# A graph kernel on one core: four bands of coordinates in one distance product, and the second group projected in the opening

**Profile.** One profiled execution on the slowest core, in us unless ns is written; L12 is line 12 of the kernel. 1 busy time (PEld: TensorE's weight loads), 2 busy tenths in 40 slices (PEclk: granted clock), 3 DMA queues, 4 the chain that ended last, 5 costly groups with the idle time before them and its releaser, 6 DMA issues.

```text
span 613.6 us, 14920 instructions
## 1 busy us (share of the span) xinstructions
PE 568.9 (93%) x4922; PEld 510.4 (83%) x4922; DVE 427.9 (70%) x984; ACT 472.5 (77%) x1534; POOL 452.7 (74%) x322
## 2 busy tenths in 40 slices
PE   3486689999999999999999999999999999999994
PEld 2365588989989898989899898989899898989792
DVE  3582567868686877878686868778685868586524
ACT  2376396978789796979788896969797888969431
POOL 6938277887979797978879797979888797963140
PEclk9855699999999999999999999999999999999998
DMA  6919172654628192735537291827355371900000
GB/s 195 220 37 220 38 192 52 175 103 128 134 95 179 34 215 60 182 75 164 105 121 142 78 196 34 208 66 177 81 154 106 124 131 61 198 19 19 1 20 17
DMA packets 51532, 69.85 MB, mean 114 GB/s; under 512 B 4537, under 2 KB 38992, under 8 KB 47280
## 3 DMA queue, kind: packets, MB, share of 16 engines
q1 hardware_dynamic: 51504, 69.50, 46.9%
HBM read 48.32 MB, written 20.97 MB: 113 GB/s over the span
## 4 chain that ended last, share of the span: by engine, by line
PE 85%; ACT 6%; DVE 3%; SPq 2%; issue 2%; DMA 1%; POOL 0%; DVEq 0%; ACTq 0%
PE ps L1056 17%; PE ps_t L1103 9%; PE ps_s L1115 5%; PE ps L1066 5%; PE ps_s L1014 4%; PE ps_s L1261 3%; ACT prob L539 3%; PE ps_s L1228 3%; PE ps L1069 2%; PE ps_t L1027 2%; PE ps_s L982 2%; PE ps L1201 2%; PE ps L1161 2%; PE ps L1181 2%; PE ps_s L1123 2%; PE ps_s L1125 2%
## 5 line engine op out<-in xcount | busy, mean ns | idle before, releaser
L539 ACT ACTIVATE prob<-prob,minus_max 128x128 f32<-128x128 f32 x512 | 198.0, 393 | 47.7 <-DVE minus_max L782 47.7
L416 POOL TENSOR_TENSOR prob<-prob,neg 128x1024 f32<-128x1024 f32 x64 | 152.8, 2388 | 5.0
L412 POOL TENSOR_TENSOR prob<-adj_t,we 128x1024 f32<-128x1024 f32 x64 | 121.4, 1897 | 31.0 <-PE ps_t L1103 26.3
L539 ACT ACTIVATION_READ_ACCUMULATOR prob<-prob,minus_max 128x1 f32 x512 | 98.6, 192 | 0.0
L782 DVE TENSOR_REDUCE minus_max<-prob 128x8 f32<-128x1024 f32 x64 | 77.9, 1217 | 1.6
L1103 PE MATMUL ps_t<-ident,prob 128*128 128x128 f32 x512 | 71.6, 285 | 0.6 <-ACT probT L551 0.6
L551 ACT ACTIVATE probT<-ps_t 128x512 f32<-128x512 f32 x128 | 68.7, 590 | 0.9 <-PE ps_t L1103 0.5
L1103 PEld LDWEIGHTS ps_t<-ident,prob 128*128 128x128 f32 x512 | 58.4, 145 | 6.7 <-issue 3.6
L737 DVE TENSOR_TENSOR prob<-ps_s,prob 128x1024 f32<-128x1024 f32 x48 | 57.6, 1200 | 0.1
L469 POOL TENSOR_TENSOR rstd<-ve,minus_half 128x4 f32<-128x4 f32 x16 | 16.3, 1018 | 46.0 <-DVE ve L895 46.0
L789 DVE RECIPROCAL rden<-sums 128x8 f32<-128x8 f32 x64 | 12.7, 198 | 52.4 <-ACT prob L539 52.4
(11 more groups left out here) (200 smaller groups left out, 1680.8 us busy)
## 6 DMA issues: line engine op xcount, KB each, us to landing
Q<-qk_dram SPq DMA_DIRECT2D x64, 256.0 KB, 4.5
qk_dram<-q_split SPq DMA_DIRECT2D x16, 512.0 KB, 2.8
qk_dram<-k_split SPq DMA_DIRECT2D x16, 512.0 KB, 3.5
K<-qk_dram SPq DMA_DIRECT2D x32, 256.0 KB, 7.5
K<-qk_dram SPq DMA_DIRECT2D x64, 128.0 KB, 7.9
xt<-in_x_dram SPq DMA_DIRECT2D x16, 256.0 KB, 4.8
adj_t<-in_adj_dram SPq DMA_DIRECT2D x16, 256.0 KB, 2.7
xr<-in_x_dram SPq DMA_DIRECT2D x16, 256.0 KB, 2.8
```

The lines of the kernel that those rows point to most:

```text
L412: gp.tensor_tensor(prob[:, b], adj_t[:, parity, b].unsqueeze(1).broadcast_to([P, H, P]), we[:, :].unsqueeze(2).broadcast_to([P, H, P]), AL ...
L416: gp.tensor_tensor(prob[:, b], prob[:, b], neg[:, b].unsqueeze(1).broadcast_to([P, H, P]), ALU.add).then_inc(edge_made, 1)
L539: last = nc.scalar.activation(prob[:, b, h], prob[:, b, h], ACT.Exp, bias=minus_max[:, b, h:h + 1], accum_out=sums[:, b, h:h + 1])
```

**Old kernel.**

| what | us |
|---|---|
| median of three runs | 612.61 |
| profiled execution, its own time | 615.35 |
| span of that execution | 613.6 |
| TensorE matmul busy, whole span | 568.9 (93%) |
| ScalarE / GpSimd / VectorE busy, whole span | 472.5 / 452.7 / 427.9 |
| one step in the loop: first score matmuls of a group at 300.56 and of the next at 334.43 | 33.87 |
| first transposes of the adjacency in step 1, start | 67.91 |
| ScalarE, both writes of `U` in one step | 1.36 |

**Reference program.**

```python
h = relu(layernorm(x))
x = x + attention(h, edge=adj, mask=adj)          # 8 heads of 16, softmax over the neighbours
h = relu(layernorm(x))
# second layer, on h:
x_conv = relu(bn2(conv17(relu(bn1(conv1(h))))) + h)
s    = h @ w_se.T + b_se                          # three coordinates for each node
sq   = sum(s * s, axis=-1)
dist = sq[:, :, None] + sq[:, None, :] - 2 * (s @ s^T)
A    = exp(-dist) * adj
msg  = relu(h @ w_msg.T + b_msg)
x_nmp = A @ msg
gi, gh = concat(x_conv, x_nmp) @ w_ih.T + b_ih, h @ w_hh.T + b_hh
r, z = sigmoid(gi_r + gh_r), sigmoid(gi_z + gh_z)
x = x + (1 - z) * tanh(gi_n + r * gh_n) + z * h
```

**Change tried.** In each step:

- the coordinates become four float32 matmuls with 32 columns of weights each, one for each graph, into four bands of 32 rows (`ps_s3`, 128x128). The rows of a band hold eight copies of the three coordinates;
- ScalarE's two activations over 3x512 become one over 128x128 (`coord_scaled`), later in its sequence;
- VectorE forms s, its square, and the rounded part and rest of the square with four operations over 128x128, then `U` with one and the block-diagonal `V` with four over 32x128, between `row_max(t, 3)` and `denominator(t, 2)`. The two DMAs from `U` to `V` go;
- the distance product becomes one matmul of 512 columns in the split type (`F32R`), and moves from the even taps to behind `pair_taps(0, 3)`. The exponential, `AT` and `ps_nmp` move back with it, the last to behind the first scores of the next group.

In the opening:

- group 1 is transposed and projected in step -1, between the first batches of weights, where only the 11 blocks that are no taps are transposed. The 25 blocks of taps and tap pairs are transposed in step 0, in seven batches, split by VectorE alone (a copy and a subtraction);
- the tap pairs are summed by GpSimd rather than by VectorE; `conv2_w` is loaded after the first stacks of Q and K, and the small vectors are loaded from ScalarE's queue;
- the first scores and the first half of the exponentials of group 1 no longer wait for the end of step 0.

```diff
# TensorE
+                if starting:
+                    hidden(0)
+                    project(0, 0)
+                    project(1, 0)
+                    setup(2, 4)
+                    values(0)
+                    hidden(1)
+                    setup(4, 5)
+                    project(0, 1)
+                    project(1, 1)
+                    setup(5, FIRST_TAPS)
+                elif not opening:
                     values(t)
                     hidden(p)
                 scores(t, 1, q)
-                if opening:
-                    pe.wait_ge(su_done, SU)
-                    hidden(p)
...
-                    product(ps_s3, W(W_S), h2T, h2_lo_made, l).then_inc(s_full, 1)
...
+                if has(l):
+                    groups(pe, h1_made, l)
+                    for b in range(G):
+                        last = mm(ps_s3[BAND * b:BAND * b + BAND, :], w_full[:, W_S, 0:BAND],
+                                  h2[:, 1 - q, b * P:(b + 1) * P], start=True, stop=True)
+                    last.then_inc(s_full, 1)
                 odd_taps()
                 scores(t, 2, q)
                 scores(t, 3, q)
+                if opening:
+                    setup(FIRST_TAPS, FIRST_TAPS + 2)
                 flip(0)
-                if opening:
-                    project(0, p)
-                    project(1, p)
                 even_taps(0, 5)
-                if has(l):
-                    groups(pe, odd_taken, l)
-                    count(pe, v_rows, l * 32 + 32)
-                    for b in range(G):
-                        last = mm(ps_dist[:, b * P:(b + 1) * P], U[:, b], V[:, b], start=True, stop=True)
-                    last.then_inc(dist_full, 1)
                 flip(1)
...
                 flip(2)
-                (the four message products stood here)
+                if opening:
+                    setup(FIRST_TAPS + 2, FIRST_TAPS + 4)
                 pair_taps(0, 3)
+                if has(l):
+                    groups(pe, uv_made, l)
+                    mm(ps_dist, U[:, :], V[:, :, :].rearrange("p b n -> p (b n)"), start=True, stop=True
+                       ).then_inc(dist_full, 1)
                 flip(3)
...
                 pair_taps(3, 5)
+                if opening:
+                    setup(FIRST_TAPS + 4, SU)
                 weigh(2)
                 weigh(3)
-                if isinstance(t, int) and t == -1:
-                    setup(2, 4)
-                    values(0)
-                    setup(4, SU)
-                if not opening:
-                    scores(p, 0, 1 - q)
+                scores(p, 0, 1 - q)
+                (the four message products stand here)
                 pair_taps(5, EVEN_TAPS)
# ScalarE
-                    for row, f in ((0, ACT.Identity), (32, ACT.Square)):
-                        last = nc.scalar.activation(U[row:row + 3, :, :].rearrange("p b n -> p (b n)"),
-                                                    ps_s3[row:row + 3, :], f, bias=se_bias[row:row + 3, :])
...
                 exp(t, 1)
+                if has(l):
+                    groups(act, s_full, l)
+                    groups(act, odd_taken, l)
+                    groups(act, coord_split, l - 1)
+                    nc.scalar.activation(coord_scaled[:, :], ps_s3, ACT.Identity, bias=pick[:, 6:7], scale=pick[:, 4:5]
+                                         ).then_inc(coord_made, 1)
# VectorE
+                    even_sums()
+                    if has(l):
+                        groups(dve, coord_made, l)
+                        groups(dve, odd_taken, l)
+                        V_.scalar_tensor_tensor(ps_coord, ps_s3, se_bias[:, :], coord_scaled[:, :], ALU.add, ALU.mult)
+                        V_.scalar_tensor_tensor(coord_hi[:, :], ps_s3, se_bias[:, :], coord_scaled[:, :],
+                                                ALU.add, ALU.mult).then_inc(coord_split, 1)
+                        groups(dve, coord_split, l)
+                        V_.tensor_scalar(ps_u, ps_coord, kind[:, 1:2], pick[:, 2:3], ALU.mult, ALU.add)
+                        V_.tensor_scalar(ps_v_side, ps_coord, kind[:, 4:5], pick[:, 3:4], ALU.mult, ALU.add
+                                         ).then_inc(coord_picked, 1)
+                        groups(dve, coord_picked, l)
+                        groups(dve, dist_full, l - 1)
+                        V_.scalar_tensor_tensor(U[:, :], coord_hi[:, :].bitcast(F32), pick[:, 0:1], ps_u, ALU.mult, ALU.add)
+                        for b in range(G):
+                            rows = slice(BAND * b, BAND * b + BAND)
+                            last = V_.scalar_tensor_tensor(V[rows, b], coord_hi[rows, :].bitcast(F32), pick[rows, 1:2],
+                                                           ps_v_side[rows, :], ALU.mult, ALU.add)
+                        last.then_inc(uv_made, 1)
                     denominator(t, 2)
...
                 denominator(t, 3)
+                if opening:
+                    setup(FIRST_TAPS + 4, SU)
+                    pick_rows()
...
-                if not opening:
-                    add_edge(p, 0)
-                    row_max(p, 0)
+                add_edge(p, 0)
+                row_max(p, 0)
...
-                if opening:
-                    add_edge(p, 0)
-                    row_max(p, 0)
# GpSimd, step -1, behind the edges of group 0
+                        gp.wait_ge(ld_c2, 16)
+                        gp.tensor_tensor(pair_n[:, :, :], c2_n[:, :, 1:TAPS - 1:2], c2_n[:, :, 2:TAPS:2], ALU.add
+                                         ).then_inc(pairs_summed, 1)
```

More of the change, by code:

```diff
@@ L49 @@
 EVEN_TAPS, ODD_TAPS = TAPS // 2 + 1, TAPS // 2
-W_V, W_O, W_MSG = range(3)
-(W_C1, W_IR0, W_IR1, W_IZ0, W_IZ1, W_IN0, W_IN1, W_S, W_HR, W_HZ, W_HN, W_TAP) = range(12)
+W_V, W_O, W_MSG, W_S = range(4)
+(W_C1, W_IR0, W_IR1, W_IZ0, W_IZ1, W_IN0, W_IN1, W_HR, W_HZ, W_HN, W_TAP) = range(11)
+COORDS = 3
+COPIES = 8
+BAND = P // G
 W_PAIR = W_TAP + TAPS
@@ L185, in build @@
         ps_qk = bank[1], bank[0]
-        ps_adjT, ps_s3, ps_v = bank[4], bank[4], bank[5]
+        ps_adjT, ps_v = bank[4], bank[5]
+        ps_coord, ps_u, ps_v_side, ps_s3 = (bank[7][:, i * P:(i + 1) * P] for i in range(4))
         ps_r, ps_gin = bank[0], bank[1]
@@ L295, in build @@
         for k in range(1, EVEN_TAPS):
-            block_src[W_PAIR + k - 1] = c2_n[:, :, 2 * k]
-        batches = [range(b, min(b + 4, BLOCKS)) for b in range(0, BLOCKS, 4)]
-        LD_VEC = 14
+            block_src[W_PAIR + k - 1] = pair_n[:, :, k - 1]
+        batches = [range(b, min(b + 4, end)) for start, end in ((0, W_TAP), (W_TAP, W_PAIR), (W_PAIR, BLOCKS))
+                   for b in range(start, end, 4)]
+        LD_VEC = 15
         SU = 4 + len(batches)
-        FIRST_PAIRS = 4 + W_PAIR // 4
+        FIRST_TAPS = 4 + -(-W_TAP // 4)
+        FIRST_PAIRS = FIRST_TAPS + -(-TAPS // 4)
         ps_setup = bank[6], bank[7]
@@ L315, in _ @@
                 sp.dma_start(n, w).then_inc(ld_w1, 16)
+            sp.wait_ge(zeros_made, 1)
+            sp.dma_start(se_n[0:COPIES * COORDS, :],
+                         w_se.unsqueeze(0).to_broadcast([COPIES, COORDS, P])).then_inc(ld_w1, 16)
             sp.dma_start(xt[:, 1], x_g[1]).then_inc(x_in[1], 16)
-            sp.wait_ge(zeros_made, 1)
             sp.dma_start(ih_n, w_ih.rearrange("(g o) c -> o g c", o=P)).then_inc(ld_w2, 16)
             sp.dma_start(hh_n, w_hh.rearrange("(g o) c -> o g c", o=P)).then_inc(ld_w2, 16)
[L320 to L330, removed]
-            def step(t, q):
-                if has(t) and has(t + 2):
+            def step(t, q):
+                starting = isinstance(t, int) and t == -1
+                opening = isinstance(t, int) and t == 0
+                if starting:
+                    groups(sp, xn1_made, 0)
+                    sp.dma_start(xt[:, 0], x_g[2]).then_inc(x_in[0], 16)
+                if has(t) and has(t + 2) and not opening:
                     groups(sp, xn1_made, t)
                     sp.dma_start(xt[:, q], x_g[t + 2]).then_inc(x_in[q], 16)
-                if has(t):
+                if has(t) and not opening:
                     groups(sp, x2_made, t - 1)
                     sp.dma_start(xr[:, :, :], x_g[t]).then_inc(xr_in, 16)
-                if has(t + 1) and not (isinstance(t, int) and t == -1):
+                if has(t + 1) and not starting and not opening:
                     groups(sp, adjT_full, t - 1)
@@ L567, in step @@
                                          ).then_inc(adjT_made, 1)
-                if not opening:
+                if not starting and not opening:
                     hidden(p)
-                if isinstance(t, int) and t == 1:
-                    exp(t, 0)
                 if has(l):
@@ L627, in step @@
                 copy_probT(3)
+                if has(l):
+                    groups(act, dist_full, l)
+                    groups(act, AT_made, l - 1)
```

(90 more changed lines are left out.)

158 lines of the change are left out of this document (85 added, 73 removed).

**Forecast.** The prediction took TensorE, never idle over 150 us, to bound the loop. 16 groups gain 16 us and the opening about 6: 612.6 - 16 - 6 = 590.6, so 591 us, range 583 to 602.

**Effect.** Change in run time: +2.8%.

The changed kernel takes 629.63 us (median of four runs, 628.0 to 629.8) against 612.49 us before: the ratio is 1.0281, 95% interval 1.0261 to 1.0302. It is 17.1 us slower; 591 was forecast.

A forecast was written before the change was run, and what follows sets the result against it.

The forecast's parts named there:

- What leaves TensorE's sequence leaves the time: In the loop: TensorE, never idle over 150 us, is the bound, so removed TensorE work shortens each step, perhaps 1.0 us.
- The sizes of the removed and added products: TensorE, each step: 0.70 and 0.89 us go, about 0.28 and 0.23 come, a gain of 1.08 us.
- the sentence on how the change could be slower: Late in each step: VectorE's chain and what follows stall TensorE 1.4 us, 0.4 more than saved; 619 us; slower 0.04.
- VectorE's nine operations: VectorE, each step: nine short added operations, 2 us, with some 8 us free, so little should show.
- The net of a step: Each loop step: 1.08 us gained on TensorE, perhaps 1.0 after a switch of types; 16 us over 16 groups.
- The opening: Before the loop: both gaps go, 4 us given back for taps in step 0, 1 to 2 won; gain about 6.
- The two gaps named: Opening, TensorE: 4.32 us held by VectorE's tap-pair sum, 4.75 us idle behind an edge addition ahead of step 1; both go.

**Why the kernel became slower, and the prediction wrong.**

The main cause: the change moves the four message products (`A @ msg`, written to `ps_nmp`, 0.91 us a step) from a place where TensorE had time to spare to one where it has none. The unchanged kernel with only these products (and ScalarE's copy of their result) moved took 627.5 us, against 612.2; the whole change took 629.6. With the products left out, the kernel before took 612.2 and the changed one 614.8.

The border between the two places is the fourth flip, the eight transposes of the fourth graph's attention weights `prob`. It waits for a copy of an earlier flip's result that ScalarE makes (`probT`).

Point by point:

- "What leaves TensorE's sequence leaves the time", since TensorE was never idle in 150 us. This is the step that failed. TensorE was busy, and yet it did not set the time in the first 22 us of each step. There ScalarE was the full engine: with the gates' tanh, the activations of h and h2, three rounds of eight exponentials and the copies of `probT` it was busy 21.71 of the 22.03 us up to the fourth flip, and TensorE's work had just been laid out to fill that time to within 0.1 us. Taking 0.89 us out of that stretch (the message products left out of the kernel before) gave 0.0 us. Behind the flip ScalarE is busy 7.25 us of 11.83, and there TensorE's work counts in full: the same products put behind the flip, in the kernel before, lengthened a step by 0.90 us. The Trainium skill, page "Perfetto Trace Analysis", section "Identifying the Most-Contended Engine", says to optimize the engine with the highest occupancy first, and to judge TensorE by its weight loads and not by its matmuls. Over 150 us that is TensorE (136.58 us of weight loads, ScalarE 130.33); in the stretch up to the fourth flip it is ScalarE (21.71 us, weight loads 20.50), and behind it TensorE (10.26, ScalarE 7.25). The trace agrees with the rule where it is taken for each stretch by itself.
- The sizes of the removed and added products: the removed coordinate product (0.70 us) and distance product (0.89) stood as predicted; of the new ones, the four narrow products took 0.36 us (0.28 predicted) and the one distance matmul 0.40 (0.23). None of it mattered. Both removed products stood in the stretch that ScalarE sets: in place of the first, TensorE waits 0.44 us for `cand` (the candidate term of the gates, from VectorE), and the next group's projection starts 4.31 us into the step against 4.38.
- The move of the message products was not priced at all. It appeared only inside the sentence on how the change could be slower, as a stall of 1.4 us behind VectorE's long chain. There is no such stall in the loop: the distance product starts right behind the tap ahead of it, and VectorE finished `V` 0.2 us earlier. It was the products' own 0.91 us. That the kernel turned out slower, as that sentence allowed, came by another way.
- VectorE's nine operations: 2 us a step estimated, 3.1 measured (332.51 to 335.60). They fit into its free time in the loop, as predicted. But they force the order: `U` and `V` are ready 20.6 us into the step, the exponential and `AT` after them (339.70, 24.7 us into it), so the message products cannot stand ahead of the fourth flip (21.6).
- The net of a step: +0.91 for the place of the message products, -0.29 for all else (from the two runs without them), and 0.63 was seen (34.51 less 33.88). Forecast was -1.0. ScalarE's work up to the flip fell by more than 1 us (21.71 to 20.26), but the flip came only 0.4 us earlier, as ScalarE now waits there: 0.57 us for GpSimd's `pair` and 0.52 us for a row maximum of VectorE in one step.
- The opening: -6 us forecast, +2.0 in the traces and nearer +5 by the medians. (The page before shows TensorE below nine tenths in the first six slices, to 92 us, and not in five.) The two gaps named are gone (4.32 us behind the pair sum, 4.75 us behind the late edge addition), but TensorE waits elsewhere: 9.93 us for the normalised group 1, 4.10 us for `aT` at the end of step 0 and 4.19 us for the second normalisation behind it. Three things stand ahead of these waits. ScalarE issues 15 small loads before its first activation of group 0, and VectorE's normalisation of group 1 takes 8.6 us instead of 1.1 (both shown below). At the end of step 0, 3.2 us of splits and 2.0 us of masks stand on VectorE ahead of `aT`. With the masks made in step -1 the wait for `aT` was 2.07 us, and the kernel's ratio to before was 1.0285, the same as without that. The other two were not tried alone, so how the loss divides is argued and not shown.
- The last step, not thought of in the prediction: +3.3 us. With no attention left to hide it, the way from the coordinates over the message products and the taps behind them to `n_lo` (the low part of the message result) lies open. Moving the message products alone, in the kernel before, put `n_lo` 0.9 us later in this step. Another 1.5 us are TensorE's clock, below, and the 0.9 that are left would be the later coordinates, which no run tried alone.
- A rival cause is out. The operation of VectorE that forms 1 - z took 1.54 us in the changed kernel and 0.43 before, because it ran beside a GpSimd product. With that product held back it took 0.43 us again, and the kernel 629.6 us, as without.

The chain of waits of the changed kernel in the last step:

```profile
605.13 0.33 DVE V L922
...
606.60 0.51 PE ps L1272
607.13 0.59 ACT ps L643
607.75 0.70 DVE AT L940
608.45 0.04 issue
608.49 1.70 PE ps L1293 x8
610.19 2.45 PE ps L1121 x12
...
613.06 0.69 DVE n_lo L968
```

`n_lo` starts 23.35 us behind the start of this step (589.71); before it was 20.04 us (598.78 behind 578.74). That is the whole 3.3 us.

The same chain in the changed kernel with that GpSimd product held back:

```profile
610.57 1.16 PE ps L1294 x8
611.73 1.48 PE ps L1122 x12
...
613.64 0.69 DVE n_lo L969
```

One window of each execution, in the middle of these pieces:

```profile
610.00:611.00 1.00, 1.00 (x6) 1.00 (x6) 0.00 (x0) 0.60 (x1) 0.00 (x0) 0.50 0.00 0
```

```profile
612.00:613.00 1.00, 1.00 (x10) 0.99 (x9) 0.00 (x0) 0.37 (x1) 0.00 (x0) 1.00 0.00 0
```

The message products and twelve tap matmuls took 4.15 us at a granted clock of 0.50 and 2.64 us at 1.00, and `n_lo` came 23.35 and 21.52 us into the step. So 1.5 of the 3.3 us depend on the clock that the execution happened to get.

The opening of the changed kernel: ScalarE's queue and its first activation of group 0, then VectorE's normalisation of group 1, then GpSimd in the same microseconds.

```profile
9.79 2.93 ACTq L503 DMA_DIRECT2D se_bias<-in_L_gnn_b_se_dram  x4
12.76 0.47 ACTq L505 DMA_DIRECT2D msg_bias<-in_L_gnn_b_msg_dram  x1
13.28 0.60 ACT L528 ACTIVATE hT_hi<-ps_s 128x512 fp32r<-128x512 f32 x1 [6.50 <-issue]
```

```profile
21.32 8.60 DVE L748 TENSOR_SCALAR xn<-xt,mv,rstd 128x128 f32<-128x128 f32 x4 [1.40 <-POOL rstd L405]
```

```profile
21.25 1.90 POOL L409 TENSOR_TENSOR prob<-adj_t,we 128x1024 f32<-128x1024 f32 x1
23.23 2.34 POOL L413 TENSOR_TENSOR prob<-prob,neg 128x1024 f32<-128x1024 f32 x1
25.52 1.90 POOL L409 TENSOR_TENSOR prob<-adj_t,we 128x1024 f32<-128x1024 f32 x1
27.50 2.34 POOL L413 TENSOR_TENSOR prob<-prob,neg 128x1024 f32<-128x1024 f32 x1
```

TensorE's waits at the end of step 0 and behind it:

```profile
65.78 1.71 PE L1301 MATMUL ps_s<-w_full,aT 128*128 128x128 f32 x8 [4.10 <-DVE aT L946]
...
72.53 1.11 PE L1048 MATMUL ps<-ident,xn 128*128 128x128 f32 x4 [4.19 <-DVE xn L748]
```

In the kernel before the activation at 13.28 starts at 10.04 us. So the first projection comes 3.2 us later (14.41, before 11.18), and TensorE then waits 9.93 us for the normalised group 1. The first scores of group 0 start at 35.99 us, before at 32.41; leaving the taps for step 0 did not make them earlier.

**What to carry to other kernels.**

An engine at 100% busy can still be paced by another: take busy times for the parts of a step and not only for the whole, look for the places where it meets the others, and compare when the other side is ready with when this side arrives. A zero of idle time there may mean slack filled to the last tenth, and then work removed ahead of the meeting is worth nothing and work moved from ahead of it to behind it costs its full length. Before trusting a saving, take the work out of the unchanged kernel altogether and time it: leaving out 0.89 us a step gave 0.0 us here. Price what moves as carefully as what goes, and price the first and last steps of a pipelined loop by themselves, where the chain that the loop hides lies open: here they lost some 8 of the 17 us.

**What the runs showed of the hardware.**

- Who starts first decides who waits. VectorE's 128x512 multiply-add took 1.54 us when it started 0.01 us behind a GpSimd product of 1.28 us, and 0.43 us when kept apart from it; the other way round, in the kernel before, VectorE started at 310.24 and GpSimd's product at 310.29 took 1.51 us and not 1.28. The Trainium skill, page "SBUF — State Buffer", section "Who interferes with whom", says that VectorE in a two-port mode and GpSimd take a shared pair of ports as a whole, and that the order of issue decides who is blocked; the trace agrees on who waits.
- In the opening the same contention looks heavier: four small VectorE operations, 1.11 us together elsewhere, lasted 8.60 us (21.32 to 29.92) while GpSimd worked with hardly a break (21.25 to 29.84). Each seems to get in only between two GpSimd operations. No run here takes it away, so this stays a reading of the trace.
- Four float32 matmuls with 32 columns of weights each, into four bands of rows, took 0.36 us together, where four with 128 columns took 0.89 us.
- In the last step of the changed kernel the granted clock was 0.50 between 609 and 612 us (the lower of its two levels, 1.2 of 2.4 GHz), after two windows of 2 us with TensorE busy 0.98 and 1.22 us and one of 1 us with 0.51. The message products took 1.70 us there, against 1.16 at full clock. In the execution of the changed kernel with one GpSimd product held back, TensorE was busy 1.05 us of 2, then 0.32, 0.90 and 0.43 us of 1, and the clock stayed at 1.00. The executions with the masks made early and with the rows of `msg` early fell to 0.50 at this place too.
